# Layer with attention: the second item's rows fetched during the projection, the last item's sums and splits shared out anew, the last output products in a row

### What is the reference?

```python
def layer(x):                                    # x: (2, 2048, 256)
    q, k, v = split(layernorm(x) @ W_qkv, 3)     # each (2, 2048, 16, 64)
    score = einsum('bihd,bjhd->bijh', q, k) / 64 ** 0.5
    w = softmax(causal(score), axis=2)
    x = x + einsum('bijh,bjhd->bihd', w, v).reshape(2, 2048, 1024) @ W_out
    lora = up_aux @ (lora_up @ (lora_down @ down_aux))
    return x + layernorm(x) @ (W + lora).T + b
```

### Which lines change?

In the projection, the queue of SyncE issues the loads of the second item's two pieces ahead of the stores of tile 6 and tile 7 at group 14; they are no longer issued at the start of attention, where ScalarE now waits for all stores at unit 2. In the last item VectorE adds 2 instead of 1 of the full units of t = 2, and 6 instead of 4 of those of t = 3, and the splits of the first output tile's four parts stand at units 12, 15, 18 and 21 instead of 24, 27, 30 and 33. In the output stage the last tile's output projection runs without the transposes of the tile before in its middle; they follow it.

```diff
@@ -221,6 +221,15 @@
                     for i, src in enumerate((k_t, q_t)):
                         sp.dma_start(raw[:, p, i, :], src[0:P, p * PIECE:(p + 1) * PIECE]).then_inc(lead["raw_loaded"][p], 16)
 
+                def load_second_piece(p):
+                    for T in range(PIECE_TILES * p, PIECE_TILES * (p + 1)):
+                        wait_stored(L // TILE + T, 0)
+                        wait_stored(L // TILE + T, K_GROUP)
+                    sp.wait_ge(lead["split_lo"], 2 * PIECE_TILES * (p + 1))
+                    for i, src in enumerate((k_t, q_t)):
+                        sp.dma_start(raw[:, p, i, :], src[0:P, L + p * PIECE:L + (p + 1) * PIECE]
+                                     ).then_inc(lead["raw_loaded"][p], 16)
+
                 def load_first_v():
                     for T in range(L // TILE):
                         for g in range(QK, GROUPS, VH):
@@ -242,6 +251,8 @@
                         for p in range(LOADS):
                             if (T, g) == (PIECE_TILES * (p + 1) - 1, LOADED_AT):
                                 load_first_piece(p)
+                            if (T, g) == (tiles - LOADS + p, LOADED_AT):
+                                load_second_piece(p)
                         if (T, g) == (L // TILE, 2):
                             load_first_v()
                         if (T, g) == PLACE_AT:
@@ -615,12 +626,12 @@
 
     ring_before = {following: ring_order(following)[0] for following in (True, False)}
     ring_last = ring_order(False)[1]
-    LATE_FULL = 4
+    LATE_FULL = (0, 1, 2, 6)
 
 
     def dve_adds(n, s):
         t, j = units[s]
-        return j >= NB * t - (LATE_FULL if n == LAST_ITEM and t == TI - 1 else 1 if t else 0)
+        return j >= NB * t - (LATE_FULL[t] if n == LAST_ITEM else 1 if t else 0)
 
     def first_dve(n, t):
         return next(j for j in range(NB * (t + 1)) if dve_adds(n, starts_of[t] + j))
@@ -676,7 +687,7 @@
         parts = [slice(p * KC // PARTS, (p + 1) * KC // PARTS) for p in range(PARTS)]
         wo_halves = [slice(0, KC // 2), slice(KC // 2, KC)]
         WO_SLOTS = (4, 5)
-        PART_SLOTS = [U - 16 + 3 * p for p in range(PARTS)]
+        PART_SLOTS = [12 + 3 * p for p in range(PARTS)]
         part_max, neg_max = lead["part_max"], lead["neg_max"]
         max_high, max_low = lead["max_high"], lead["max_low"]
         scores = [ps(f"scores{i}", [P, 2, TILE]) for i in range(2)]
@@ -804,8 +815,6 @@
                 for of_engine in lead["stored"]:
                     for of_stage in of_engine:
                         sp.wait_ge(of_stage, lead["all_stored"])
-                for p in range(LOADS):
-                    load_piece((0, 1), p)
                 sp.dma_start(consts["wo_raw"][:], w_out.rearrange("(k p) n -> p k n", p=P)).then_inc(wo_loaded, 16)
                 for n in range(2 * PAIRS):
                     item(n // 2, n % 2, n < LAST_ITEM, n + 1 < LAST_ITEM, n > 0)
@@ -995,6 +1004,11 @@
                 def item(pair, u, following, previous=True):
                     n = pair * 2 + u
                     for s, (t, j) in enumerate(units):
+                        if (n, s) == (0, 2):
+
+                            for of_engine in lead["stored"]:
+                                for of_stage in of_engine:
+                                    act.wait_ge(of_stage, lead["all_stored"])
                         exponentials(n, s)
                         if s == 0 and following:
 
@@ -1353,8 +1367,11 @@
                 def step(T, u):
 
                     out_project(T, u, [0, 1])
-                    transposes(T - 1, 1 - u)
+                    if T < tiles - 1:
+                        transposes(T - 1, 1 - u)
                     out_project(T, u, [2, 3])
+                    if T == tiles - 1:
+                        transposes(T - 1, 1 - u)
                     feed_forward(T - 1, 1 - u)
 
 
```

### What does the profiler show before the change?

The page is one execution under the profiler, slowest core; times in us unless marked ns, Lnnn a source line. Parts: engine busy times, 40 slices in busy tenths (PEclk is TensorE's granted clock), DMA queues, the critical chain, the costliest instruction groups (busy, mean ns, idle before and its releaser), DMA issues. The chain is left out here.

```text
span 1875.8 us, 34882 instructions
## 1 busy us (share of the span) xinstructions
PE 1780.3 (95%) x13720; PEld 1055.6 (56%) x13720; DVE 1246.0 (66%) x2091; ACT 789.0 (42%) x982; POOL 968.6 (52%) x532
## 2 busy tenths in 40 slices
PE   7999998999999999999999999999999999998998
PEld 5877776545545444445445455454554455444897
DVE  5364652767676767676767767676767677747565
ACT  3222113454545454545354454545454545454221
POOL 1011000666675758485766656676657585746211
PEclk9999999999999999999999999999999999999999
DMA  5646445212121212122121223121212121023551
GB/s 207 225 180 233 165 157 210 73 47 80 42 74 47 69 52 69 47 69 75 46 69 47 81 57 80 35 80 41 74 47 71 50 69 52 24 75 115 183 181 57
DMA packets 153858, 171.39 MB, mean 91 GB/s; under 512 B 48202, under 2 KB 94816, under 8 KB 153696
## 3 DMA queue, kind: packets, MB, share of 16 engines
q1 hardware_dynamic: 153696, 169.17, 28.7%
HBM read 97.02 MB, written 71.57 MB: 90 GB/s over the span
## 5 line engine op out<-in xcount | busy, mean ns | idle before, releaser
L1033 DVE TENSOR_REDUCE f_part_max<-b_ring 128x1 f32<-128x512 f32 (+3 forms) x1200 | 675.4, 604 | 290.5 <-PE b_ring L863 193.4
L964 ACT ACTIVATE b_probs<-b_scores 128x1024 f32<-128x1024 f32 (+3 forms) x640 | 564.6, 898 | 608.2 <-PE b_scores L834 342.7
L1147 POOL TENSOR_TENSOR b_sum_pool<-b_sum_pool,b_probs 128x1024 f32<-128x1024 f32 x237 | 569.4, 2403 | 32.1 <-POOL b_sum_pool L1147 0.5
L834 PE MATMUL b_scores<-b_split 64*128 64x512 f32 (+2 forms) x1920 | 296.8, 418 | 0.0
L834 PE MATMUL b_scores<-f_split 64*128 64x512 f32 (+2 forms) x1920 | 296.1, 416 | 0.0
L1147 POOL TENSOR_TENSOR b_sum_pool<-b_probs 128x1024 f32<-128x1024 f32 x48 | 114.7, 2389 | 309.8 <-DVE g_sum_dve L1079 198.1
L899 PE MATMUL b_o_acc<-b_probs,b_v_in 128*64 128x512 f32 (+3 forms) x1280 | 269.5, 542 | 2.3 <-ACT b_probs L964 2.3
L899 PE MATMUL b_o_acc<-b_probs,f_v_in 128*64 128x512 f32 (+3 forms) x1280 | 270.4, 543 | 0.0
L834 PEld LDWEIGHTS b_scores<-b_split 64*128 64x128 f32 x1920 | 179.8, 189 | 12.2
L834 PEld LDWEIGHTS b_scores<-f_split 64*128 64x128 f32 x1920 | 179.9, 188 | 11.0
L1073 DVE TENSOR_TENSOR g_sum_dve<-g_sum_dve,b_probs 128x768 f32<-128x768 f32 (+2 forms) x195 | 160.3, 822 | 35.5 <-ACT b_probs L964 30.9
(11 more groups left out here) (138 smaller groups left out, 2219.2 us busy)
## 6 DMA issues: line engine op xcount, KB each, us to landing
f_raw<-k_t SPq DMA_DIRECT2D x32, 512.0 KB, 4.7
f_raw<-q_t SPq DMA_DIRECT2D x32, 512.0 KB, 5.8
g_recip<-r_t SPq DMA_DIRECT2D x128, 128.0 KB, 3.0
o_t<-g_o_norm SPq DMA_DIRECT2D x64, 256.0 KB, 2.0
q_t<-a_stage_a SPq DMA_DIRECT2D x32, 256.0 KB, 2.3
q_t<-a_stage_d SPq DMA_DIRECT2D x32, 256.0 KB, 2.0
k_t<-a_stage_a SPq DMA_DIRECT2D x32, 256.0 KB, 2.0
k_t<-a_stage_d SPq DMA_DIRECT2D x32, 256.0 KB, 2.0
```

Source lines behind the costliest of these rows:

```text
L834: last = nc.tensor.matmul(scores[s % 2][:, h, lo:TILE], a[u][head(h), keys], b[u][head(h), queries], start=False, stop=(term == 2 and not ...
L964: nc.scalar.activation(probs[s % PR][:, :, off:], scores[s % 2][:, :, off:], ACT.Exp, scale=scale).then_inc(exp_done, 1)
L1033: nc.vector.tensor_reduce(part_max[:, h, ib, c:c + 1], rowwise[h][:, 0:width], AX.X, ALU.max).then_inc(chunk_reduced, 1)
L1147: nc.gpsimd.tensor_tensor(sum_pool[:], first, probs[s % PR][:], ALU.add).then_inc(pool_added, 1)
```

### How fast was the old version?

| | us |
|---|---|
| median of 3 runs | 1877.65 (1874.08 to 1879.98) |
| the profiled execution's own time | 1877.58 |
| its span | 1875.8 |
| TensorE busy, whole span | 1780.3 (95%) |
| VectorE, ScalarE, GpSimd busy | 1246.0, 789.0, 968.6 |
| TensorE busy in 310 to 320 us / 320 to 330 us | 4.15 / 7.49, granted clock 0.98 / 0.68 |
| TensorE busy in 1660 to 1680 us | 17.72 of 20, granted clock 0.91 |
| TensorE busy in 1720 to 1740 us | 14.94 of 20, granted clock 0.83 |
| DMA share in 300 to 310 us | 0.51, 192 GB/s |
| exponentials of units 12 and 13 of the last item begin | at 1663.57 |
| a tile's feed-forward products, at 1856.00 | 3.62 |

### What happened to the run time?

Run time went down by 1.1%.

The whole change takes 1855.8 us (median of 4 runs, 1854.02 to 1860.62) against 1877.2 us (median of 4 runs, 1874.08 to 1879.98): a ratio of 0.9894, with a 95% interval of 0.9874 to 0.9913, about 20 us faster. Two further series of it gave 0.9905 (0.9887 to 0.9923) and 0.9907 (0.9888 to 0.9925), so 17.5 to 20 us. The prediction had 9 us.

A forecast was written before the change was run, and what follows sets the result against it. TensorE was taken as busy 95% of the span, so gains come only where it stands still. The terms 5 + 1 - 1 + 1 + 3 gave 9 us, hence 1868.5 us, range 1862 to 1875.

The forecast's parts named there:

- The fetch removes the wait at the start of attention: Start of attention: fetching rows in the projection removes some 5 us of wait and about 1 us of slow clock.
- The loss: Projection: loads sharing the queue with the stores were expected to cost under 1 us, entered as 1 us in the sum.
- The last item nets 1 us: Last item: about 4 us come free from moved sums and earlier splits, 3 us taken back for waits, net 1 us.
- The last tile gives 3 us: Last output tile: projection ends 1.3 us earlier, 2.90 us idle filled, last transposes and feed-forward at full clock; counted 3 us.

The follow-up runs named there:

- the sums alone: Kernel before with only the last item's sums moved from GpSimd to VectorE, splits at their old units: 1875.99 us, ratio 0.9992.
- the splits alone: Kernel before with only the first output tile's splits moved to units 12, 15, 18 and 21: 1877.95 us, ratio 0.9993.

### Why was the prediction wrong: the waits were the right ones, the slow clock behind the last item was not counted?

The main cause of the outcome is that three idle places of TensorE shrank, from 6.10 to 0.93 us at the start of attention, from 4.21 to 1.09 ahead of the output stage and from 2.90 to 0.64 ahead of the last transposes, and that each had cost twice: once as a wait, once as products at half clock behind it. The prediction forecast 9 us faster. Between five fixed events of the traces (the first scores, two loads of v, the first product and the first transposes of the output stage), without the fourteen attention items in the middle, the three places gave 15.2 us; the timed series gave 17.5 to 20.

- *The fetch removes the wait at the start of attention: right.* The idle of 6.10 us fell to 0.93. Counted were 5 us of wait, 1 us of clock and 1 us lost to the stores; the stretch from the first scores to the next load of v fell from 12.3 to 5.83 us, 6.4 us, which is about 5.2 of wait and, as the kernel with filled places below shows, about 1.3 of clock. The loss did not come: the first scores appeared at 313.1 to 313.9 us in three profiles, 313.3 and 313.4 before. So this term was 1.4 us too small.
- *The last item nets 1 us: the step that failed.* The prediction set 4 us that come free against 3 us that the early splits cost. The waits it named were the right ones: the last exponential's 3.87 us went, the output stage's idle fell from 4.21 to 1.09 us, and ScalarE did stand 2.08 us for the load at unit 12 and, in three profiles, 0.76 to 2.51 us for the next load at unit 18, as forecast. But the net to the output stage was 2.5 us. The price was smaller than it looked: TensorE's stop of 2.44 us behind that load took the place of one of 2.28 us for VectorE's sums, which the kernel before had and the prediction did not count. All its stops of over 0.25 us in the last item and ahead of the output stage together fell from 9.4 us to 6.0 to 7.0 in three profiles. And no clock at all was counted behind the seam, the start of the output stage: the first output tile fell from 24.7 to 22.6 us although its products are the same, with the granted clock at 1.00 in its first five microseconds instead of 0.50 to 0.58. Together 4.6 us where 1 was counted, 3.6 of the 6.2 us missing. With only that part changed the kernel took 1867.4 us, 9.2 us less (5.6 to 13.0), and 7.0 us less between those events.
- *The last tile gives 3 us: right in kind, 1.2 us too small.* The prediction named 1.3 us for the order, 0.9 us for the transposes and 1.8 us for the last products, which is 4.0, and then wrote down 3. The rest of the output stage fell by 4.2 us. A part of that is luck: in the whole change without the early fetch, and without the last item's new shares, the same short gaps of 1.15 and 0.65 us were followed by 5.38 us for the last products instead of 3.69, and that stretch fell by 3.2 and 2.8 us only.
- *The clock is a price of its own: shown.* With products that nobody reads put into the idle places of the kernel before, and every wait left in, the start of attention fell by 1.3 us, the first output tile by 2.1, the rest by 2.8, and the time by 9.4 us (6.2 to 12.6). Those 2.1 us are the term that the sum lacked. Over the timed executions the granted clock averaged 0.991 to 0.992 in the kernel before, 0.998 with the places filled and 0.997 to 0.998 in the whole change. In rows: the last 16 feed-forward products took 5.46 us behind 2.90 us of idle, and 3.69 us where the gap was filled, or had gone in six profiles of eight. The Trainium skill, in "TensorE: Matmul & The Clock Gate", Part 1, gives two levels, 1.2 and 2.4 GHz, chosen by how busy the engine has been; the granted clock here agrees, 0.66 on average over the ten microseconds of the last products before and 1.00 with the gap filled.
- *Where the last item still loses.* VectorE stood 6.49 and 5.65 us at its reciprocals in good part because the small transfers of the denominators were issued behind the loads of 1 MB of output rows. With them issued first, and the splits a few units later, these waits were 2.60 and 0.75 us, and TensorE's stops 1.61 and 0.58 us instead of 2.44 and 2.47. All of the first drop and 2.6 of the second's 4.9 us are the order; the rest is VectorE coming later. With the splits moved later and one sum given back to GpSimd, but the queue as it was, the stop only moved: TensorE then waited 2.53 and 3.26 us for VectorE. By time neither version could be told from the whole change (ratios to the kernel before of 0.9902 and 0.9923, beside 0.9894 to 0.9907).
- *The range was too narrow for the size of the doubt.* Its fast end, 1862 us, lay 6.5 us below the middle, while three terms could each be off by 1 to 4 us on the same side.

What stays open: the timed series lie 2 to 5 us beyond the 15.2 us found between the events. The fourteen items between, on which the change does not act, differed by 3 to 7 us between profiles of one kernel, and took the same on average before and after (1232.9 and 1233.0 us). Two other numbers fit the remainder: the profiled executions of the kernel before lay 2.4 us below the medians of their series on average, those of the whole change 1.2 us above, so the profiles make the gain look some 3.6 us smaller than the medians do. Where in an execution those microseconds lie could not be settled with one profile per series.

### What carries over to other kernels?

Price an idle place of TensorE as its wait plus the products behind it at half clock, and look for that second part in the next stage too: here it was worth 1.3, 2.1 and 2.8 us beside waits of 6.1, 4.2 and 2.9 us. It is not owed every time, so give it a range: 2.81 us of idle ahead of the output stage once cost no clock. Where two engines finish late together, look at both: with the sums alone or the splits alone the output stage still began after 4.62 or 3.50 us of idle, with both after 1.28; between the fixed events they gave 4.1 and 1.9 us, together 7.0. Small transfers that an engine waits for belong into the queue ahead of large loads that nobody needs yet.

### What did the runs show of the hardware?

Idle of 2.90 us ahead of the last transposes was followed by half clock in all seven profiles that had it: the 16 products behind them took 5.33 to 6.67 us, the 8 transposes 1.09 to 1.97, so where the clock fell was not fixed. Gaps of 1.15, 0.64 or 0.65, and 1.15 us in a row left the clock up in six profiles of eight (3.69 us for the same 16 products) and not in the other two (5.38 us). Ahead of the output stage, idle of 3.50 to 5.54 us was followed by a granted clock of 0.50 to 0.66 over the first five microseconds in seven profiles, idle of 0.50 to 2.81 us by 1.00 in nine.

VectorE and GpSimd slow each other. In the whole change's last item the same split of 128 x 1024 took 1.22 us while GpSimd stood still and 3.40 us beside its adds (3.39 and 3.40 in two other versions), and GpSimd's product of 128 x 512 took 1.30 us while VectorE stood still and 2.27 us beside its sums. First VectorE's two rows, then GpSimd's, which stands 14.14 us up to 1665.27:

```profile
1662.23 1.22 DVE L1107 TENSOR_TENSOR f_split<-f_raw,f_split 128x1024 fp32r<-128x1024 f32 x1
1675.93 3.40 DVE L1107 TENSOR_TENSOR f_split<-f_raw,f_split 128x1024 fp32r<-128x1024 f32 x1
```

```profile
1665.27 1.30 POOL L1146 TENSOR_TENSOR g_o_norm<-g_o_raw,g_recip 128x512 f32<-128x512 f32 x1 [14.14 <-DMA g_recip<-r_t]
...
1670.03 11.55 POOL L1161 TENSOR_TENSOR b_sum_pool<-b_sum_pool,b_probs 128x1024 f32<-128x1024 f32 x4
1681.53 2.27 POOL L1146 TENSOR_TENSOR g_o_norm<-g_o_raw,g_recip 128x512 f32<-128x512 f32 x1
```

The Trainium skill, in "SBUF — State Buffer", section "SBUF: two separate sides", calls their common port pair an exclusive lock, which a VectorE instruction with two inputs in SBUF, the on-chip memory, takes against a GpSimd instruction that reads SBUF, and whose loser waits for the whole instruction; 2.18 us more beside an add of some 2.9 us (11.55 / 4) agrees with that.
